# Batch 0's query, key and value projections made in column groups around the last transposes

## The edit

Columns of twelve tiles (0 to 11) are projected before and between the transposes of the last two pairs: k and v of half 0 ahead of pair 6, q of half 0 and k and q of half 1 ahead of pair 7. Behind pair 7's transposes v of half 1 is made for 14 tiles, and after pair 7's copy the rest: four tiles of five products, two tiles of the sixth. Because `flat[0]` and `flat[1]` are in use by the transposes, k of half 1 goes to `mflat[0]` and v of half 1 to `flat[0]` in batch 0. The other batches are made as before.

```diff
--- before.py
+++ after.py
@@ -371,6 +371,8 @@
         mflat = [memp[r][:].rearrange("p a c -> p (a c)") for r in range(2)]
         posi = pos.bitcast(mybir.dt.uint32)
         ffn_banks = [work[3], flat[0]]
+
+        first_banks = [[work[0], work[3]], [work[1], mflat[0]], [work[2], flat[0]]]
 
         X2_FROM = 2
         X2_LAG = X2_FROM + 3
@@ -1162,7 +1164,9 @@
                 dve.wait_ge(k_copied[e], b + 1)
 
                 dve.wait_ge(qkv_done[e], 3 * b + 2)
-                qb, kb, vbk = (work[0:3] if e == 0 else [work[3], flat[0], flat[1]])
+                qb, vbk = (work[0], work[2]) if e == 0 else (work[3], flat[1])
+                if b == 0:
+                    qb, vbk = first_banks[0][e], first_banks[2][e]
                 dve.tensor_tensor(kv[:, e], kbuf[:, e], vbk[:, 0:S], ALU.mult).then_inc(kv_step, 1)
                 dve.wait_ge(kv_step, 2 * (2 * b + e) + 1)
                 dve.tensor_tensor_scan(kvt[:, e], ones[:, 0:1].to_broadcast([P, S]), kv[:, e], 0.0,
@@ -1603,7 +1607,8 @@
 
             def keys(b, e):
                 act.wait_ge(qkv_done[e], 3 * b + 1)
-                act.copy(kbuf[:, e], (work[1] if e == 0 else flat[0])[:, 0:S]).then_inc(k_copied[e], 1)
+                bank = first_banks[1][e] if b == 0 else work[1] if e == 0 else flat[0]
+                act.copy(kbuf[:, e], bank[:, 0:S]).then_inc(k_copied[e], 1)
 
             keys(0, 0)
             keys(0, 1)
@@ -2145,24 +2150,46 @@
                         pe.wait_ge(x2T_copied, t - EARLY - X2_LAG)
                     turn_norm(n + 1, (n + 1) % 2)
                 down(n - 1, (n - 1) % 2, SHARED)
-            for p in range(NT - EARLY - X2_LAG + 1, NT // 2):
-                turn_x2(p)
+            x2T_groups = x2T[:, :, 0:S].rearrange("p c (g x) -> p c g x", g=NSEG)
+
+            def project_first(w, e, t0, t1, count=False):
+
+                bank = first_banks[w][e][:, 0:S].rearrange("p (g x) -> p g x", g=NSEG)[:, :, 4 * t0:4 * t1]
+                for c in range(DC):
+                    ins = pe.matmul(bank, wqkvT[:, w, c, e * P:(e + 1) * P], x2T_groups[:, c, :, 4 * t0:4 * t1],
+                                    start=(c == 0), stop=(c == DC - 1))
+                if count:
+                    ins.then_inc(qkv_done[e], 1)
+
+
+            there = NT - 4
+            pe.wait_ge(x2T_copied, there // 2)
+            project_first(1, 0, 0, there)
+            project_first(2, 0, 0, there)
+            turn_x2(NT // 2 - 2)
+            project_first(0, 0, 0, there)
+            project_first(1, 1, 0, there)
+            project_first(0, 1, 0, there)
+            turn_x2(NT // 2 - 1)
+            pe.wait_ge(x2T_copied, NT // 2 - 1)
+            project_first(2, 1, 0, NT - 2)
+            pe.wait_ge(x2T_copied, NT // 2)
+            for w in (1, 2, 0):
+                project_first(w, 0, there, NT, True)
+            project_first(1, 1, there, NT, True)
+            project_first(2, 1, NT - 2, NT, True)
+            project_first(0, 1, there, NT, True)
 
             def project(b, e):
 
                 banks = [work[0], work[1], work[2]] if e == 0 else [work[3], flat[0], flat[1]]
-                if b:
-
-                    pe.wait_ge(vh_done[e], b)
+                pe.wait_ge(vh_done[e], b)
                 for w in (1, 2, 0):
                     for c in range(DC):
                         ins = pe.matmul(banks[w][:, 0:S], wqkvT[:, w, c, e * P:(e + 1) * P],
                                         x2T[:, c, b * S:(b + 1) * S], start=(c == 0), stop=(c == DC - 1))
                     ins.then_inc(qkv_done[e], 1)
 
-            pe.wait_ge(x2T_copied, NT // 2)
-            project(0, 0)
-            project(0, 1)
             pe.wait_ge(y_out, NT + JOBS)
             def project_o(b):
                 m = b % 2
```

## The computation

```python
x = x + _layernorm(_L0_attn_ref(_layernorm(x), ...))   # 4 x 512 x 256, segmented memory attention, 16 heads
x = x + _layernorm(_L0_ffn_ref(_layernorm(x), ...))    # 8 experts, top 1, and a shared expert
x = x + _layernorm(_L1_attn_ref(_layernorm(x), ...))   # the last stage begins here
x = x + _layernorm(_L1_ffn_ref(_layernorm(x), ...))

def _L1_attn_ref(x, Wq, Wk, Wv, Wo):
    q, k, v = x @ Wq, x @ Wk, x @ Wv
    kvt = jnp.cumsum(k * v, axis=-2) * denom
    return (q * kvt) @ Wo.T
def _L1_ffn_ref(x, weight, scale_weight, bias):
    return x @ (weight * scale_weight[:, None]).T + bias
```

## Where the time went without the edit

| | |
|---|---|
| measured time, median of 3 (range) | 1204.02 us (1202.7 to 1204.91) |
| the profiled execution's own time; its span | 1204.57 us; 1202.8 us |
| PE busy | 1136.4 us, 94% |
| VectorE (DVE) busy | 765.1 us, 64% |
| ScalarE (ACT) busy | 598.5 us, 50% |
| chain that ended last, on PE | 87% |
| mean granted TensorE clock | 0.981 |

### One profiled run, no edit

One profiled execution on the slowest core, in us unless ns is written; L12 is line 12 of the kernel. 1 busy time (PEld: TensorE's weight loads), 2 busy tenths in 40 slices (PEclk: granted clock), 3 DMA queues, 4 the chain that ended last, 5 costly groups with the idle time before them and its releaser, 6 DMA issues.

```text
span 1202.8 us, 21673 instructions
## 1 busy us (share of the span) xinstructions
PE 1136.4 (94%) x7828; PEld 833.7 (69%) x7828; DVE 765.1 (64%) x2120; ACT 598.5 (50%) x1432; POOL 235.8 (20%) x271
## 2 busy tenths in 40 slices
PE   5989999999999999999999999999879999997984
PEld 3677786877878778787787877877546666563543
DVE  4776677877768777686777867784501111494786
ACT  5656656556576565755756657565323333331110
POOL 4212111121122221122212122110310001350111
PEclk9989999999999999999999999999989999998997
DMA  9000000000000000000000000035711110121012
GB/s 310 15 1 15 14 1 19 1 19 19 2 18 2 19 18 2 19 1 19 19 2 19 2 19 6 1 111 184 279 54 44 49 44 32 52 79 53 1 36 70
DMA packets 44231, 50.17 MB, mean 42 GB/s; under 512 B 3448, under 2 KB 39936, under 8 KB 44000
## 3 DMA queue, kind: packets, MB, share of 16 engines
q1 hardware_dynamic: 41488, 41.57, 10.7%
q0 software_dynamic: 2640, 7.21, 1.8%
HBM read 36.45 MB, written 12.32 MB: 41 GB/s over the span
## 4 chain that ended last, share of the span: by engine, by line
PE 87%; DVE 8%; issue 2%; POOL 1%; ACT 1%; DMA 1%; POOLq 0%; DVEq 0%; ACTq 0%
PE work L1667 19%; PE work L1973 10%; PE work L1761 10%; PE work L1685 10%; PE readp L1776 9%; PE memp L1798 6%; PE memp L1992 5%; PE work L1711 3%; PE work L1737 3%; PE work L1697 3%; PE work L1749 2%; PE memp L2178 1%; PE memp L1984 1%; PE work L1721 1%; DVE lnst L938 1%
## 5 line engine op out<-in xcount | busy, mean ns | idle before, releaser
L551 POOL TENSOR_TENSOR arena<-arena,ones_s 128x512 f32<-128x512 f32 x128 | 135.4, 1063 | 621.8 <-ACT arena L1296 429.3
L1667 PE MATMUL work<-arena,wqkv 128*128 128x512 f32 x512 | 240.9, 603 | 0.7 <-ACT arena L1269 0.7
L1317 ACT ACTIVATE arena<-readp,rden 64x128 f32<-64x128 f32 x448 | 162.0, 362 | 68.7 <-DVE rden L720 62.6
L1667 PEld LDWEIGHTS work<-arena,wqkv 128*128 128x128 f32 x512 | 90.0, 191 | 81.5 <-issue 76.6
L1973 PE MATMUL work<-arena 128*128 (+1 forms) x312 | 140.5, 592 | 0.6 <-issue 0.6
L726 DVE SCALAR_TENSOR_TENSOR delta<-readp,rden,arena 64x128 f32<-64x128 f32 x384 | 134.5, 350 | 9.6
L1296 ACT COPY arena<-work 128x512 f32<-128x512 f32 x128 | 74.7, 583 | 124.4 <-PE work L1667 124.0
L793 DVE SCALAR_TENSOR_TENSOR arena<-arena 128x512 f32<-128x512 f32 (+1 forms) x192 | 90.8, 508 | 62.4 <-POOL arena L551 38.4
L968 DVE TENSOR_TENSOR arena<-arena,work 128x512 f32<-128x512 f32 x39 | 26.8, 687 | 162.8 <-ACT arena L1489 162.8
L1776 PEld LDWEIGHTS readp<-mem,arena 128*128 128x128 f32 x896 | 113.0, 192 | 24.3 <-issue 23.2
L1685 PE MATMUL work<-wqkv,arena 128*128 128x128 f32 x1024 | 127.8, 278 | 0.0
(11 more groups left out here) (182 smaller groups left out, 1542.1 us busy)
## 6 DMA issues: line engine op xcount, KB each, us to landing
arena<-in_L_ffn_w_gate_up_dram SPq DMA_DIRECT2D x8, 1024.0 KB, 14.3
arena<-in_L_ffn_w_down_dram SPq DMA_DIRECT2D x8, 512.0 KB, 12.3
arena<-rows_by_expert SPq DMA_DIRECT2D x23, 128.0 KB, 2.0
outputs_by_expert<-arena POOLq DMA_DIRECT2D x23, 128.0 KB, 2.0
arena<-in_L_attn_x_dram SPq DMA_DIRECT2D x4, 512.0 KB, 5.5
wqkv<-in_L_attn_Wq_dram SPq DMA_DIRECT2D x16, 128.0 KB, 2.5
wqkv<-in_L_attn_Wk_dram SPq DMA_DIRECT2D x16, 128.0 KB, 2.5
wqkv<-in_L_attn_Wv_dram SPq DMA_DIRECT2D x16, 128.0 KB, 2.6
```

The lines of the kernel that those rows point to most:

```text
L551: pool.tensor_tensor(plus1[:, qk], raw[:, qk, g], ones_s[:].to_broadcast([P, S]), ALU.add).then_inc(plus1_done[c], 1)
L1317: ins = act.activation(fromm[own(r + p), g % 2, jj + r], readp[r][o, p, 0:DK], ACT.Copy, scale=rden[o, i % 2, b:b + 1])
L1667: ins = pe.matmul(w[:], wqkv[:, m, qk, x], xT[:, x, g], start=(x == 0), stop=(x == DC - 1))
```

## On the chip

The kernel needs nearly the same time, 0.41% less.

The kernel went from 1204.3 us to 1198.94 us (medians of 7 runs each; 1202.7 to 1205.59 before, 1198.26 to 1200.74 after). The ratio is 0.9959 with a 95% interval of 0.9948 to 0.9971: by it the kernel is 4.9 us faster, between 3.5 and 6.3 us. The profiled span went from 1202.8 to 1197.1 us.

The account below looks back on a forecast made before the run. The prediction took TensorE's waits for VectorE, and VectorE's wait for batch 0's projections, as the bound. 6.5 us gained less 1.5 us for a slower output projection gave 5.0 us, so 1199.0 us, range 1196.8 to 1201.2.

Parts of the forecast that it names:

- two gaps of over 3 us: Before the last two pairs' transposes, TensorE idles a little over 3 us each, waiting for VectorE; the moved columns go there.
- twelve passes, 3.9 us: Twelve passes of 384 columns fit in the second gap, before the last pair's transposes, which had 3.37 us of idle.
- three quarters of the columns: About three quarters of batch 0's projection columns move into the two idle stretches before the last transposes.
- The narrow passes: Behind the last transposes and four passes of 448 columns, 24 short passes take about 0.13 us each.
- VectorE's second chain: In batch 0, VectorE's two 2.7 us chains run back to back; the second starts at 1098.7 instead of 1105.19.
- Two effects: Busy TensorE keeps 2.4 GHz in batch 0's projections; about 3.7 us of idle then slows its output projection, costing 1.5 us.
- The way to a slower time: Narrow, strided passes take 0.28 us each at half clock, 13 us for 24; kernel ends near 1206; slower has chance 0.02.
- the sum: For batch 0's stage: 6.5 us earlier on VectorE's chain less 1.5 us in the output projection, 5.0 us gained.

## Looking back

### Why the prediction was right

**The main cause.** The kernel became about 5 us faster because most of the columns of batch 0's projections are made while TensorE had been waiting: 20 passes of 384 of the 24 x 512 columns, 62%, in two waits for VectorE, and 4 of 448, 15%, behind the last transposes, where TensorE had waited 0.74 us for their copy. The output projection of batch 0 starts 16.22 us behind the last tile's output copy, and started 22.94 us behind it before. With the same pieces all behind the last copy it started at 23.03 us and the kernel took 1203.77 us (ratio 1.0002, 0.9993 to 1.0011): the cut itself does nothing.

**The bound.** The prediction said that TensorE waits for VectorE's norm in two gaps of over 3 us, and that VectorE then waits for the projections. The gaps shrank to 0.48 us and zero, and the norms weren't delayed: the last transposes start 7.54 us behind the zero in both traces (1092.60 less 1085.06, 1091.01 less 1083.47).

**What that rested on.** The prediction let twelve passes, 3.9 us, fit into a wait of 3.37 us. They fit, but with nothing to spare, and because the transposes ahead of them took 0.66 us at the full clock instead of 1.11: the two groups of transposes start 4.48 us apart in both traces, and the passes with the transposes fill all of it.

**The sizes.** The prediction put three quarters of the columns into the gaps; counted by passes, as it went on, it was 62%, and the error touched no time. Eight passes of 384 columns in the first gap and twelve in the second were priced at 0.32 us each; from start to start they take 0.33. The narrow passes were priced at 0.13 us and take 0.11 (twelve between 1093.03 and 1094.37). VectorE's second chain was to start at 1098.7, which is 13.64 us behind the zero; it started at 13.41. The stage was to gain 6.5 us up to the output projection and gained 6.72.

**The clock.** Two effects were named, and both came. The projections ran at the full clock instead of 0.75. With the gaps filled but all projections still made behind them, the stage gained 2.23 us and the kernel took 1201.06 us (ratio 0.9974): that is the part of the clock in the stage, somewhat under half of the net gain. (That kernel's whole time was 3.1 us below that of the kernel before; in its trace the later output projections, which were not changed, took 12.76 us in sum against 14.27.) Moving the columns is worth the 4.49 us from 20.71 to 16.22. And the output projection, now behind 3.82 us of idle, took 5.38 us instead of 3.69; 1.5 us had been set aside and it cost 1.68. With that idle filled by unused work it took 3.69 us again at the same start. So the sum is 2.23 + 4.49 - 1.68 = 5.04 us, where 5.0 had been predicted. The Trainium skill, in "TensorE: Matmul & The Clock Gate", section "What's actually happening", has two levels of this clock, 1.2 and 2.4 GHz, and lets activity release the lower one. The trace agrees on the levels: in the kernel before, the 0.75 over the projections' first 7 us is 0.50 up to 1098 us and 1.00 from 1099 us on, after TensorE had been busy since 1094.45.

**The way to a slower time.** It was that the narrow, strided passes don't pipeline and meet a half clock, 13 us in all. The 24 narrow passes took 2.8 us (1093.03 to 1095.87), at the full clock. The 0.28 us are one pass from its start to its end, and the passes overlap. Even for the most part at half clock, in the kernel that made half 1 whole behind the last copy, twelve of them took 2.37 us, and not the 3.4 us that 0.28 us a pass would make.

**What the sum left out.** The last batch's first eight passes with the last matrix took 3.55 us where they had taken 2.89; the clock stayed at 0.50 for longer there, behind a gap of the same length (7.85 us, and 7.84 before). The later three output projections took 14.45 us in sum where they had taken 14.27. These make 0.84 of the 0.93 us that were lost behind the stage. Between the two traces that is hidden by a difference of 1.59 us that comes about in the first 80 us, in unchanged work: 0.73 us in eight transposes near the start, and 0.73 us around 70 to 80 us, where the granted clock was 0.66 before and 0.83 after. Repeated runs of one kernel spread over 2.5 us and more, so neither can be told in the measured time. The stage came out as the sum foretold, 5.04 us against 5.0. That the kernel's time lies within 0.1 us of the forecast is in part luck, since these other terms reach 1.59 us.

### What to carry to other kernels

When an engine waits for the last pieces of an input, make what depends only on the earlier pieces in that wait, and keep the tail small: here the columns of a product could be cut at almost no cost down to 128 (0.11 us a pass; one of 64 columns still took 0.10). Look at what the earlier finish uncovers: here the chain on VectorE became the bound, and TensorE's new idle of 3.8 us lowered its clock for just the work that the chain releases. Count such a gain by stage from fixed points in both traces, since a whole run moves by a microsecond or two on its own.

### What the runs showed of the hardware

An equal idle doesn't give an equal clock. In all six traces batches 1 to 3 start their output projection behind 1.96 or 1.97 us of idle, and of these 18 projections 8 took 3.69 us and 10 between 5.09 and 6.75 us. This idle doesn't stand alone: ahead of it are only 1.30 us of transposes, and ahead of those another wait of 0.46 to 0.63 us. Where batch 0's output projection followed 0.38 to 1.21 us of idle with product passes right ahead, it took 3.69 us in all five traces. Three of the kernel after, and one of the kernel with the pieces behind the last copy, in their timelines:

```profile
1119.11 5.38 PE L2205 MATMUL memp<-arena 128*128 128x256 f32 x16 [1.97 <-DVE arena L1176]
...
1142.14 3.69 PE L2205 MATMUL memp<-arena 128*128 128x256 f32 x16 [1.97 <-DVE arena L1176]
...
1163.48 5.38 PE L2205 MATMUL memp<-arena 128*128 128x256 f32 x16 [1.97 <-DVE arena L1176]
```

```profile
1125.01 6.75 PE L2196 MATMUL memp<-arena 128*128 128x256 f32 x16 [1.97 <-DVE arena L1176]
```

The sum of the three was 14.27 us before, 14.45 after, and 12.76 with the gaps filled but nothing moved, so an edit in front of them can seem to gain or lose 1.7 us though nothing in them was changed. The Trainium skill, in "TensorE: Matmul & The Clock Gate", section "What's actually happening", says that the point at which the clock changes is not tied to the kernel's own start and varies from run to run. That fits these rows, but no run here shows it apart from other causes.

The clock also fell after TensorE had resumed. In the changed kernel it stood at 1.00 through the idle up to 1099.6 us and fell when the output projection had begun. With half 1 made whole behind the last copy, 2.50 us of idle were followed by transposes at full speed (0.66 us), a wait of 0.74 us, and then twelve narrow passes in 2.37 us instead of 1.50, at a granted clock of 0.50. With both of the long waits filled the same passes ran at 1.00. So the price of an idle can fall on work that comes later than the first behind it.
